# Graph attention and mixture-of-experts attention as one stage, expert scores in pairs of heads

**Profiler page.** The page is one execution under the profiler, slowest core; times in us unless marked ns, Lnnn a source line. Parts: engine busy times, 40 slices in busy tenths (PEclk is TensorE's granted clock), DMA queues, the critical chain, the costliest instruction groups (busy, mean ns, idle before and its releaser), DMA issues. The chain is left out here.

```text
span 709.6 us, 13029 instructions; the slowest of 8 cores (702.6 to 709.6 us)
## 1 busy us (share of the span) xinstructions
PE 633.8 (89%) x4422; PEld 463.7 (65%) x4422; DVE 503.7 (71%) x1607; ACT 371.1 (52%) x1030; POOL 361.3 (51%) x599
## 2 busy tenths in 40 slices
PE   2999999998999999999999996898866899999932
PEld 1778888884777777777777774555544677776621
DVE  5454554348999999999999997256757535676673
ACT  1123322325888888888888883534440334333310
POOL 2541111125899999999999996035554302030110
PEclk9999999998999999999999999777997799999975
DMA  7110000000000000000000000110000000000000
GB/s 193 34 51 15 16 16 1 1 1 1 1 1 1 1 1 2 2 1 2 1 2 1 1 1 28 33 30 17 17 1 0 1 1 1 2 1 10 1 8 15
DMA packets 11190, 9.13 MB, mean 13 GB/s; under 512 B 3061, under 2 KB 10614, under 8 KB 11126
## 3 DMA queue, kind: packets, MB, share of 16 engines
q1 hardware_dynamic: 10624, 8.29, 4.1%
q10 hardware_dynamic: 502, 0.01, 0.0%
HBM read 7.77 MB, written 0.52 MB: 12 GB/s over the span
## 5 line engine op out<-in xcount | busy, mean ns | idle before, releaser
L801 POOL TENSOR_TENSOR r_scale<-r_spread,minus_half 128x2 f32<-128x2 f32 x240 | 168.9, 704 | 30.3 <-DVE r_spread L916 18.3
L836 PE MATMUL r_p_z<-ffn_w,r_hT 128*128 128x128 f32 x960 | 172.6, 303 | 0.0
L836 PEld LDWEIGHTS r_p_z<-ffn_w,r_hT 128*128 128x128 f32 x960 | 126.5, 192 | 29.1 <-issue 0.7
L60 DVE BATCH_NORM_STATS2 r_bn<-r_h 128x6 f32<-128x256 f32 x240 | 103.6, 431 | 8.7 <-ACT r_h L858 2.7
L854 ACT ACTIVATE r_t<-r_p_z 128x256 f32<-128x256 f32 x232 | 89.0, 384 | 28.7 <-PE r_p_z L836 11.0
L858 ACT ACTIVATE r_h<-r_h 128x256 f32<-128x256 f32 x240 | 98.3, 410 | 0.0
L825 PE MATMUL r_p_hT<-ident,r_h 128*128 128x128 f32 x480 | 94.6, 279 | 1.9 <-POOL r_h L807 1.9
L911 DVE SCALAR_TENSOR_TENSOR r_h<-r_t,r_p_z 128x256 f32<-128x256 f32 x232 | 93.4, 403 | 0.0
L868 ACT ACTIVATE r_hT<-r_p_hT 128x256 f32<-128x256 f32 x240 | 90.6, 378 | 2.9 <-PE r_p_hT L825 2.9
L807 POOL TENSOR_SCALAR r_h<-r_h,r_scale 128x128 f32<-128x128 f32 x210 | 79.0, 376 | 0.0
L898 DVE TENSOR_SCALAR r_h<-r_h,r_scale 128x128 f32<-128x128 f32 x240 | 73.3, 306 | 0.4 <-POOL r_scale L801 0.4
(11 more groups left out here) (312 smaller groups left out, 1201.6 us busy)
## 6 DMA issues: line engine op xcount, KB each, us to landing
g_adj<-in_adj SPq DMA_DIRECT2D x8, 256.0 KB, 3.0
a_adj<-in_adj SPq DMA_DIRECT2D x8, 256.0 KB, 2.6
x<-in_x SPq DMA_DIRECT2D x8, 128.0 KB, 7.2
g_w<-in_conv SPq DMA_DIRECT2D x1, 576.0 KB, 10.2
g_w<-in_conv SPq DMA_DIRECT2D x1, 512.0 KB, 8.0
out<-x SPq DMA_DIRECT2D x4, 128.0 KB, 1.8
g_w<-in_wih SPq DMA_DIRECT2D x1, 384.0 KB, 10.8
w_late<-in_w_late SPq DMA_DIRECT2D x1, 322.0 KB
```

The source lines that it names most:

```text
L60: return dve.bn_stats(six, two_tiles.rearrange("p t d -> p d t"))
L801: pool.tensor_tensor(scale[:, g, :], spread[:, g, :], c["minus_half"][:, 0:TG], ALU.pow)\
L836: last = pe.matmul(bank[:, a, :], hT[:, g, a, :], w[:, :], start=False, stop=True, skip_group_check=True)
```

**Old kernel.**

| | before |
|---|---|
| median of 3 runs | 709.9 us |
| the profiled execution | 711.32 us |
| its span | 709.6 us |
| PE busy | 633.8 us (89%) |
| DVE busy | 503.7 us (71%) |
| ACT busy | 371.1 us (52%) |
| POOL busy | 361.3 us (51%) |

**Reference program.**

```python
# layer 3, graph attention, 8 batches a core, 256 tokens, 4 heads of 32
q, k = heads(lrelu(xn @ W_q)), heads(lrelu(xn @ W_k))
adj_h = adj[:, None] * sigmoid(einsum('bhxd,bhyd->bhxy', q, k) * hd ** -0.5)
deg = sum(adj_h, -1); dis = where(deg > 0, deg ** -0.5, 0)
Y = einsum('bhxy,bhyd->bhxd', dis[..., :, None] * adj_h * dis[..., None, :], lrelu(xn @ W_lin + b))
x = x + layernorm(Y)
# layer 4, expert attention, the core's 4 own batches, 4 heads x 4 experts, keys shared by the experts of a head
sx = einsum('bsh,ndh->bnsd', xn, hl_w) + hl_b
q = einsum('bnsd,neod->bneso', sx, wq); k, v = sx @ wk, sx @ wv      # per head
att = softmax(einsum('bnesd,bntd->bnest', q, k) * d ** 0.5 + causal)
out = einsum('bnest,bntd->bnesd', att, v)
mixed = sum over experts of out * softmax(out @ gate_w + gate_b)
hn = layernorm(mixed + sx[arange(nh), arange(nh)])                   # the residual: batch h, head h
hx = layernorm(fc2(relu(fc1(hn))) + hn)
x = x + hx * softmax(hx @ fgate_w)
```

**Modification.** The two attentions become one stage with one list of operations on each engine: step n of an engine's loop calls `graph`, `head` or `own` with an offset, and the order within a step differs from engine to engine. The graph attention takes the own batches before the head batches (`batch`), the head batches are turned and multiplied one by one, and the residual is first needed by own batch 0's mixture. In the expert attention a job is now two heads: their matmuls stand in separate row tiles of 32 rows (`tile_position=(h * HD, 0)`), head k of the pair in bank k, so that `kT`, `ku`, `kr` and `pick` need no zero rows and become a fourth as large; the masks keep the full array. A maximum's reduction and an exponential each cover both banks. The sum over experts is two additions in place of one reduction, and the degrees are read from PSUM without a copy. The diff, cut to its core:

```diff
-            "to_row": sb("to_row", [P, E, HD]), "kT": sb("kT", [P, 2, H, N]),
+            "to_row": sb("to_row", [P, E, HD]),
-            "pick": sb("pick", [P, H, E, P], BF16), "top2": sb("top2", [P, J, H, HD], BF16),
+            "pick": sb("pick", [P, E, P], BF16), "top2": sb("top2", [P, J, H, HD], BF16),
...
+    PAIRS = H // 2
+    JOBS = len(ROUNDS) * PAIRS
...
+        def batch(g):
+            return B_HEAD + g if g < B_OWN else g - B_OWN
...
+        def own(m, op, *part):
+            if m >= 0 and m % 3 == 0 and m // 3 < B_OWN:
+                op(m // 3, *part)
...
+            def degree_rows(g):
+                pe.wait_ge(s["ah0_ready"], g + 1)
+                pe.wait_ge(s["ah1_ready"], g + 1)
+                if g <= 5:
+                    after(pe, s["qk_ready"], g + 3)
+                by_head(p_in[:, 0:N], g, lambda m, h: c["ones"][:, 0:HD]).then_inc(s["degT_psum"], 1)
...
-        def maxima(b, n):
-            h, (to, start, count) = n % H, TOP_ROUNDS[n // H]
-            width = P * (to + 1)
-            if n == 0:
-                pe.wait_ge(s["round_ready"], b + 1)
-            after(pe, s["top_ready"], b * JOBS + n - 1)
-            bank = p_s[:, n % 2, :]
-            for e in range(count):
-                pe.matmul(bank[:, e * width:(e + 1) * width], qu[:, b % 2, start + e, to * P:(to + 1) * P],
-                          ku[:, b % 2, h, 0:width], start=e == 0, stop=False, skip_group_check=True)
-            pe.matmul(bank.rearrange("p (e c) -> p e c", e=count)[:, :, width - P:width], ident16[:, :],
-                      below[:, :].rearrange("p (o c) -> p o c", o=1).broadcast_to([P, count, P]),
-                      start=False, stop=True, skip_group_check=True).then_inc(s["s_psum"], 1)
-        def weights(b, n):
-            q, h, (frm, to) = b % 2, n % H, ROUNDS[n // H]
-            if n == 0:
-                pe.wait_ge(s["topT_ready"], b + 1)
-                pe.wait_ge(s["rest_ready"], 2 * b + 2)
-            after(pe, s["weighed"], b * JOBS + n - 1)
-            bank = p_t[:, n % 2, :]
-            if frm == to:
-                pe.matmul(bank.rearrange("p (e c) -> p e c", e=E), ident16[:, :],
-                          above[:, :].rearrange("p (o c) -> p o c", o=1).broadcast_to([P, E, P]),
-                          start=True, stop=False, skip_group_check=True)
-            for e in range(E):
-                pe.matmul(bank[:, e * P:(e + 1) * P], pick[:, h, e, :], topT[:, to * P:(to + 1) * P],
-                          start=e == 0 and frm != to, stop=False, skip_group_check=True)
-            keys, queries = slice(frm * P, (frm + 1) * P), slice(to * P, (to + 1) * P)
-            product(pe, bank, (ku[:, q, h, keys], kr[:, q, h, keys]), (qu[:, q, :, queries], qr[:, q, :, queries]),
-                    False, True).then_inc(s["t_psum"], 1)
...
+            def maxima(b, i):
+                to, first, count = TOP_ROUNDS[i // PAIRS]
+                width = P * (to + 1)
+                if i == 0:
+                    pe.wait_ge(s["ku_ready"], b + 1)
+                    pe.wait_ge(s["qu_ready"], b + 1)
+                after(pe, s["top_ready"], b * JOBS + i)
+                pair_heads = [(k, (i % PAIRS) * 2 + k) for k in range(2)]
+                for e in range(count):
+                    for k, h in pair_heads:
+                        r = rows_of(h)
+                        pe.matmul(p_max[:, k, e * width:(e + 1) * width], qu[r, b % 2, first + e, to * P:(to + 1) * P],
+                                  ku[r, b % 2, 0:width], start=e == 0, stop=False, tile_position=(h * HD, 0),
+                                  skip_group_check=True)
+                for k, h in pair_heads:
+                    last = pe.matmul(p_max[:, k, :].rearrange("p (e c) -> p e c", e=count)[:, :, width - P:width],
+                                     ident16[:, :], below[:, :].rearrange("p (o c) -> p o c", o=1).broadcast_to(
+                                         [P, count, P]), start=False, stop=True, skip_group_check=True)
+                last.then_inc(s["max_psum"], 1)
...
+            def weights(b, i):
+                q, (frm, to) = b % 2, ROUNDS[i // PAIRS]
+                if i == 0:
+                    pe.wait_ge(s["topT_ready"], b + 1)
+                    pe.wait_ge(s["kr_ready"], b + 1)
+                    pe.wait_ge(s["qr_ready"], b + 1)
+                after(pe, s["weighed"], b * JOBS + i)
+                keys, to_q = slice(frm * P, (frm + 1) * P), slice(to * P, (to + 1) * P)
+                pair_heads = [(k, (i % PAIRS) * 2 + k) for k in range(2)]
+                if frm == to:
+                    for k in range(2):
+                        pe.matmul(p_t[:, k, :].rearrange("p (e c) -> p e c", e=E), ident16[:, :],
+                                  above[:, :].rearrange("p (o c) -> p o c", o=1).broadcast_to([P, E, P]),
+                                  start=True, stop=False, skip_group_check=True)
                 for e in range(E):
+                    for k, h in pair_heads:
+                        r = rows_of(h)
+                        pe.matmul(p_t[:, k, e * P:(e + 1) * P], pick[r, e, :], topT[r, q, to_q],
+                                  start=e == 0 and frm != to, stop=False, tile_position=(h * HD, 0),
+                                  skip_group_check=True)
+                for n, (key, query) in enumerate(((ku, qu), (kr, qu), (ku, qr))):
+                    for k, h in pair_heads:
+                        r = rows_of(h)
+                        last = pe.matmul(p_t[:, k, :], key[r, q, keys], query[r, q, :, to_q], start=False, stop=n == 2,
+                                         tile_position=(h * HD, 0), skip_group_check=True)
+                last.then_inc(s["t_psum"], 1)
...
+            for n in range(STEPS_ALL):
+                own(n - 34, first_fc)
+                graph(n - 12, result)
+                own(n - 28, values0)
+                own(n - 25, maxima, 3)
+                graph(n - 11, degrees)
+                own(n - 36, turn_fout)
+                own(n - 26, turn_maxima)
+                own(n - 27, weights, 1)
+                own(n - 28, weights, 4)
+                own(n - 36, final_gate)
+                own(n - 29, sums1)
+                own(n - 28, sums0)
+                graph(n - 9, score)
+                own(n - 21, turn_own)
+                own(n - 24, maxima, 1)
+                own(n - 25, maxima, 4)
+                own(n - 28, weights, 5)
+                own(n - 22, keys_values)
+                own(n - 25, maxima, 5)
+                own(n - 34, second_fc)
+                own(n - 27, weights, 2)
+                own(n - 29, gate)
+                graph(n - 12, turn_result)
+                own(n - 30, turn_values)
+                head(n - 24, multiply_head)
+                own(n - 21, multiply_own)
+                own(n - 33, turn_fx)
+                own(n - 28, values1)
+                graph(n - 8, project_qk)
+                own(n - 26, weights, 0)
+                own(n - 29, turn_gate)
+                graph(n - 8, project_lin)
+                own(n - 24, maxima, 2)
+                own(n - 27, weights, 3)
+                graph(n - 9, turn_adj)
+                graph(n - 10, degree_rows)
+                head(n - 23, turn_head)
+                own(n - 22, queries)
+                if n == 30:
+                    return_heads(0)
+                graph(n - 7, turn_x)
+                own(n - 23, maxima, 0)
...
+            def weigh_keys(b, i):
+                act.wait_ge(s["t_psum"], b * JOBS + i + 1)
+                if i == 0:
+                    after(act, s["v1_psum"], b)
+                    after(act, s["s1_psum"], b)
+                h = (i % PAIRS) * 2
+                act.activation(wT[:, i // PAIRS, h:h + 2, :], p_t, ACT.Exp, scale=HD ** 0.5).then_inc(s["weighed"], 1)
...
+            def enter_head(k):
+                dve.wait_ge(s["shift_ready"], B_OWN + k + 1)
+                after(dve, s["heads_xT_psum"], k - 1)
+                normalise(heads_xn[:, k % 2, :, :], k).then_inc(s["heads_xn_ready"], 1)
+            def enter_own(b):
+                dve.wait_ge(s["shift_ready"], b + 1)
+                after(dve, s["ex_psum"], b - 1)
+                normalise(exn[:, b % 2, :, :], B_HEAD + b).then_inc(s["exn_ready"], 1)
...
+            def cut_k(b):
+                dve.wait_ge(s["kv_ready"], b + 1)
+                dve.tensor_copy(ku[:, b % 2, :], kv[:, b % 2, 0:N]).then_inc(s["ku_ready"], 1)
+            def cut_q(b):
...
+            def reduce_max(b, i):
+                to, first, count = TOP_ROUNDS[i // PAIRS]
+                h = (i % PAIRS) * 2
+                dve.wait_ge(s["max_psum"], b * JOBS + i + 1)
+                if i == 0:
+                    after(dve, s["top2_ready"], b)
+                dve.tensor_reduce(top[:, to, h:h + 2, first:first + count],
+                                  p_max.rearrange("p a (e c) -> p a e c", e=count), AX.X, ALU.max)\
```

(212 more changed lines are left out.)

1149 lines of the change are left out of this document (469 added, 680 removed).

**Effect.** Faster: a run takes 4.0% less time than it did.

The changed kernel took 682.4 us (median of 4 runs) against 710.6 us for the kernel before on the same chip (median of 4): 0.960 of it, 95% interval 0.958 to 0.963.

A forecast was written before the change was run, and what follows sets the result against it. The prediction took TensorE to bound the kernel where the change acts, VectorE not far below. About 28 us from pairs, 12 from the seam and 4 from the tail made 44 us, giving 666 us, between 645 and 690.

The forecast's parts named there:

- Fp32 row tiles overlap, so picks and products halve: Expert attention: row-tiled fp32 matmuls of head pairs run nearly twofold, halving 48 jobs of picks and products of 0.97 us.
- The maxima halve: Expert attention: pairing heads halves the 48 jobs of maxima, 0.40 us each before their mask.
- 28 of the 33 us survive: Expert phase: 66 us halved saves 33 us, counted as about 28 because VectorE then needs about TensorE's time.
- The graph phase gains about nothing: Graph attention: near 10 us of TensorE per batch, expected to gain about nothing.
- The seam is filled, 12 us: Between graph and expert attention: 40 us with TensorE a third idle or slow, filled by own batches first, saving 12 us.
- the way to the other side: Expert pairs fill both banks: 48 waits of about 1.1 us cost 53 us, kernel about 730; over 2% slower given 0.05.
- The tail shrinks by 4 us: Last batch's chain of small operations stays; the finish of the batch before it moves out, saving 4 us.

**Why the prediction held in range and missed in its terms.**

The forecast was 666 us, 645 to 690, and the kernel took 682.4 us against 710.6 us. Direction and main mechanism were right: the main cause of the gain is that the matmuls of two heads run at once in separate row tiles, and the rest is the new order. With the products and maxima on the full array again, in the new order, the kernel took 698.6 us. So these pairs are worth 16 us of the 28 us, and the order together with the pairs of the picks 12 us. Below, the main phase is the time from the first to the last exponential of the expert weights, the seam what lies between the last graph result and the first exponential, and the tail what follows the last one; all marks are medians of the eight cores. The sum said 44 us, and term by term:

- **"Fp32 row tiles overlap, so picks and products halve": right.** 48 jobs (one head each) of 0.97 us, halved, are 23 us. At full clock the main phase took 108.1 us with products and maxima on the full array and 90.3 us with the maxima alone there: 17.8 us for the products (both kernels build padded keys on VectorE, the first more of them). The picks add an estimated 5.7 us (93.5 us with them on the full array, less 87.8 us worked out for the change at full clock).
- **"The maxima halve": this step failed.** 9.6 us were counted, by halving the 0.40 us of a 128-column job for all 48 jobs. With the maxima alone on the full array the kernel took 682.3 us, no longer than the change, and at an equal clock the pairs are worth 2.5 us. I took the overlap of four row tiles in the graph scores for a law. Two thirds of the jobs have 256-column matmuls: there two heads took 0.44 us in tiles and 2 x 0.24 us on the full array. What holds them back is open.
- **"28 of the 33 us survive": 21 did, and not for the reason given.** The 5 us held back were meant for VectorE, which did not bound the phase: it was busy 58.3 of 93.4 us. The main phase went from 112.9 to 92.4 us. At full clock it would be 110.6 to an estimated 87.8 us. From 26 us of pairs (17.8 + 5.7 + 2.5) 3 us go to the new list; masks and full-array matmuls between the tiles, and a pair that fills both banks, are candidates that were not tried. A further 4.6 us (92.4 less 87.8, an estimate) go to the clock: in the last own batch TensorE fell from 2.4 to 1.2 GHz for about 10 us on all cores. With slower picks it had a stretch just as idle (busy 3.11 of 4 us, against 3.10 before the fall) and did not fall, so the pairs' waits are not shown to be the cause. The kernel before lost 3.1 us on half of its cores (113.7 against 110.6 us), by a fall right behind the first exponential (clock 0.50 from 564.0 to 570.8 us on its slowest core). I had left the clock out of the main phase altogether.
- **"The graph phase gains about nothing": this step failed.** Its 10 us of TensorE per batch were taken as its work. The last graph result came 26 us earlier (508.1 against 534.0 us). Before, the batches ran as a loop through two engines: the next scores waited for a sigmoid that stood last in ScalarE's list. Moving that one line in the kernel before, and nothing else, gave 701.3 us, 0.987 of it, with the last graph result 7.5 us and the first exponential 7.4 us earlier, and about 2 us more from a clock that fell on fewer cores. The rest of the 26 us was not taken apart. Of it some 10 us lie in the last two batches (9.0 and 11.8 us each before, 4.9 and 5.8 us after on the slowest cores), among which the work of own batch 0 no longer stands. In the first batches of the new order one took 6.5 us, with TensorE busy 19.56 of 20 us at full clock.
- **"The seam is filled, 12 us": this step failed.** The first exponential came 10.7 us earlier, but from the graph phase; the seam itself grew from 19.9 to 34.6 us. Between 509.0 and 544.7 us TensorE still ran at a mean clock of 0.60. The kernel before had woven the start of own batch 0, down to its first maxima, into the last graph results. In the new order own batches come first, yet own batch 0 began its expert attention only behind the last graph result, since each engine's list has it there. Preparing its first projection ahead of that result did not move the first exponential (542.5 against 542.9 us): behind it six pairs of maxima run one after the other with their reductions, 1.2 us each. That is the loss which the prediction had named as the way to the other side, each pair waiting for the reduction of the one before; it showed here, where little else was there to do. In the main phase TensorE was busy 91.3 of 93.4 us.
- **"The tail shrinks by 4 us": it grew by 4.1 us**, from 39.1 to 43.2 us on every core. The chain through the last batches starts later behind the last values. This is read from the traces and was not tried. Before (VectorE's last masked values, then the transpose that begins the feed-forward of the batch before last):

```profile
673.22 0.69 DVE L1767 TENSOR_TENSOR e_outT<-t_pair,e_nonzero 128x512 f32<-128x512 f32 x1 [1.99 <-PE t_pair L1549]
...
676.33 0.38 PE L1618 MATMUL t_adj_kv<-ident,e_fx 128*128 128x128 f32 x2
```

and after:

```profile
640.20 0.69 DVE L1704 TENSOR_TENSOR t_outT<-t_pair,t_nonzero 128x512 f32<-128x512 f32 x1 [0.41 <-PE t_pair L1269]
...
648.32 0.66 PE L1338 MATMUL t_p_kv<-ident,t_fx 128*128 128x128 f32 x2 [2.13 <-DVE t_f_low L1855]
```

That transpose began 3.1 us behind the last values before and 8.1 us behind them after: it waits for the final logits of yet another batch, which stand on VectorE behind the gates of the last one.

So the errors had both signs, and that the time fell within the range is in part luck: an unforeseen gain in the graph phase stood against a seam that grew, maxima that did not halve, a clock that fell and a longer tail.

**What to carry to other kernels.**

Size what row tiling gives per shape: the expert products of 512 columns won 1.8 times by two tiles, the maxima of 256 columns 1.1 times. Before taking a stretch of "90% busy" as work, look at its clock and at what its next matmul waits for: here moving one activation, too late in ScalarE's list, brought the first exponential forward by 7.4 us. When a phase is shortened, look at what had been woven into it: here the seam behind it grew by 15 us. And compare parts of two kernels at the same clock: one fall of some 10 us hid most of the 5.7 us (an estimate) that the pairs of the picks are worth.

**What the runs showed of the hardware.**

- The main phase of one kernel took only a few distinct times on the cores of one run, told apart by the clock: 110.6 us at 1.00, 112.2 us at 0.98 and 113.7 us at 0.97 before. So cores of one kernel differed here by 3 us through the clock alone.
- Equally idle stretches did and did not lead to half clock. With the maxima on the full array one core was busy 3.03 of 4 us and then fell, another was busy 3.02 of 4 us and stayed at full clock.
- A 512-column matmul of the products on the full array started 0.22 us behind the last (623.24 to 623.46 in the trace of before), with all eight cores at work.
